# Flamingo block on eight cores: where the zero-point sums come from, and the order of the down product's halves

## The chip, the cores and the metric

The kernel runs on the 8 cores of one Trainium2 chip. Core b computes batch entry b; no core talks to another. The metric is the device time in microseconds (us) of the slowest core; medians over runs are compared.

## The reference

Per batch entry, x and ctx are 128 tokens by 512 features. First a small cross attention, then a feed-forward block whose three weight matrices are stored as 4-bit words:

```
x  = x + tanh(g_xattn) * attention(ctx, ctx, layernorm(x))
Wd = scales[g_idx[k], n] * (w4[k, n] - (z4[g_idx[k], n] + 1))      # the same for gate, up and down
h  = silu(xf @ Wg) * (xf @ Wu)                                      # xf = layernorm(x), 512 -> 1376
x  = x + tanh(g_ffn) * (h @ Wd)                                     # 1376 -> 512
```

Gate and up have 4 groups of input rows with a scale and a zero point per column; down has 10 groups. The term `- (z4 + 1) * scale` depends on the row only through its group. So it can leave the weights: for each token the inputs are summed by group, and the sums (4 per token for gate, 4 for up, 10 for down) are multiplied by a small table of zero points times scales. The kernel does it so.

## The kernel before, in words

Everything is float32 with tokens in the 128 partitions. The 1376 hidden columns are three chunks c = 0, 1, 2 of 352, 512 and 512 columns. Each engine (TensorE or PE, VectorE or DVE, ScalarE or ACT, GpSimd or POOL, SyncE or SP) runs its own list, written out by hand; they meet at semaphores.

- **Weights.** For each tile of 128 input rows, PE spreads the scales over the rows by a one-hot matrix into a ring of four PSUM banks (`gather`, L662 and L658). DVE multiplies word minus centre with it (`weight(n)`, L430), for chunks 0 and 1 and seven tiles of down. For chunk 2 and four tiles of down ("late"), ACT copies scales and words to SBUF (L571, L581) and POOL multiplies them (`form_late`, L346, two SBUF inputs).
- **Gate and up.** 24 jobs j, each one matmul of a tile of the turned input `x2T` with a weight tile (`project(j)`, L680); a PSUM bank gathers four of them. Jobs of chunk 0 are j = 0 to 7 (gate at even j, up at odd), chunk 1 has 8 to 15, chunk 2 has 16 to 23. Behind some jobs stand the gathers for later weights: gathers 12 to 15 behind job 7, gathers 16 to 19 behind job 9. A gather may overwrite a ring bank once the weight made from it four gathers earlier is formed: gather 17 waits for `weight(11)`.
- **Sums of x.** Behind job 5, `sum_tokens` (L687) multiplies the one-hot tile `hot_sum` (stationary, its 128 columns are the one-hots repeated) with `x2T`, four matmuls. The result stands group by token. DVE copies it (`sum_split(0)`, L467) and splits it into bfloat16 parts (`sum_split(1)` and `(2)`, L470, two SBUF inputs). `zeros_part` (L696) multiplies them with the zero table into the gate and up banks.
- **Hidden.** ACT takes tanh of the gate bank (`gate_tanh`, L589), DVE forms the hidden chunk (L441, L459), PE turns it (`turn_hidden`, L709), and ACT copies it to `hiddenT` (`copy_hidden`, L594).
- **Down.** 11 tiles i of 128 rows: 0 to 2 from chunk 0, 3 to 6 from chunk 1, 7 to 10 from chunk 2. `project_down` (L729) multiplies tile i of `hiddenT` with one or both halves (256 columns each) of weight tile i, into two PSUM banks. Before each chunk's tiles `sum_down` (L718) multiplies the one-hots (`hot_down_sum`) with `hiddenT`: 3, 4 and 4 matmuls. DVE splits the result (L478, L481), and `zeros_part_down` (L737) adds it, once for each half. DVE adds the residual half by half (L555), and SP and ACT store the halves.

A float32 matmul stands as two records in the profile, a turn (transpose) as one.

Of the kernel before, what the change touches and what calls it, by code (L numbers as in the profile page):

```python
# [29 lines left out]
P = 128  # L30
D = 512
# [74 lines left out]
def build_program():  # L106
# [14 lines left out]
    with ExitStack() as stack:  # L121
# [19 lines left out]
        w_gu = [sb(f"w_gu{c}", [P, 2, KT, WIDTH[c]], F32) for c in range(3)]  # L141
        late_words = sb("late_words", [P, LATE, D], BF16)
        w_down = sb("w_down", [P, DT, D], F32)
# [18 lines left out]
        hot_sum = sb("hot_sum", [P, KT, P], F32)  # L162
        hot_down_sum = sb("hot_down_sum", [P, DT, DOWN_SUM_ROWS], F32)
# [18 lines left out]
        down_ps = [psum[:, bank, 0:HALF] for bank in (2, 3)]  # L182
# [33 lines left out]
        def table_place(c, gu):  # L216
# [26 lines left out]
        (summed, sums_split, projected, tanh_made, gated_made, hidden_made, hidden_cleared, hidden_turned, hiddenT_copied,  # L243
         down_summed, down_sums_split, down_done, y_made) = (sem(n) for n in (
             "summed", "sums_split", "projected", "tanh_made", "gated_made", "hidden_made", "hidden_cleared", "hidden_turned",
             "hiddenT_copied", "down_summed", "down_sums_split", "down_done", "y_made"))
# [3 lines left out]
        @block.sync  # L250
        def _(sp):
            sp.dma_start(ctx_order[:, :], ctx_order_in).then_inc(ctx_order_loaded, 16)
            sp.dma_start(x_order[:, :], x_order_in).then_inc(x_order_loaded, 16)
            sp.dma_start(consts[:, :], consts_in).then_inc(consts_loaded, 16)
            sp.dma_start(ints[:, :], ints_in).then_inc(ints_loaded, 16)
            sp.dma_start(scale_parts[:, 0, :], scales_in).then_inc(scales_loaded, 16)
            for c in range(3):
                sp.dma_start(words[c][:, :, :], words_in[c]).then_inc(words_loaded[c], 16)
            sp.dma_start(down_words[:, :, :], down_in).then_inc(down_loaded, 16)
            sp.wait_ge(y_made, 1)  # L260
            sp.dma_start(out[:, 0:HALF], y[:, 0:HALF]).then_inc(stored, 16)
            sp.wait_ge(stored, 32)

        @block.gpsimd
        def _(pool):
# [86 lines left out]
            for copy in range(2):  # L352
                pool.tensor_copy(hot_down_sum[:, :, copy * PARTS * GD:(copy + 1) * PARTS * GD], hot_down[:, 0:DT, 0:PARTS * GD]).then_inc(hot_down_sum_made, 1)
            for i in range(DIRECT, DT):
                form_late(late_of(3, 0, i), w_down[:, i, :])

        @block.vector
        def _(dve):
# [55 lines left out]
            def weight(n):  # L414

                if n < LATE_JOBS:
                    c, gu, t = jobs[n]
                    if gu == 0 and t == 0:
                        dve.wait_ge(unpacked, c + 1)
                    tile, source, byte = w_gu[c][:, gu, t, 0:WIDTH[c]], words[c][:, gu, :], t  # L420
                    scale = gather_bank(gather_of(c, gu, t))[:, 0:WIDTH[c]]
                else:
                    c, gu, t = 3, 0, n - LATE_JOBS
                    slot, byte = DOWN_WORDS[t]
                    if t == 0:
                        dve.wait_ge(unpacked, 6)
                    tile, source = w_down[:, t, :], down_words[:, slot, :]
# [34 lines left out]

            def sum_split(n):

                if n == 0:
                    dve.wait_ge(summed, 1)
                    dve.tensor_copy(sum_left[:, 0, :], sums_ps).then_inc(sums_split, 1)  # L467
                else:
                    dve.wait_ge(sums_split, n)
                    dve.scalar_tensor_tensor(out=sum_left[:, n, :], in0=high_half(sum_left[:, n - 1, :]),  # L470
                                             scalar=consts[:, C_LEFT_GU + n - 1:C_LEFT_GU + n],
                                             in1=sum_left[:, n - 1, :], op0=ALU.mult, op1=ALU.add).then_inc(sums_split, 1)

            def down_sum_split(n):

                if n == 0:
                    dve.wait_ge(down_summed, 1)
# [54 lines left out]
            for n in range(8, 10):  # L532
                weight(n)
            sum_split(0)
            weight(10)
# [14 lines left out]
            form_hidden(2)  # L550
            for n in range(3):
                down_sum_split(n)
            for half in range(2):
                dve.wait_ge(down_done, half + 1)
                dve.scalar_tensor_tensor(out=y[:, half * HALF:(half + 1) * HALF], in0=down_ps[half],  # L555
                                         scalar=tanhs[:, 1:2], in1=x2[:, half * HALF:(half + 1) * HALF],
                                         op0=ALU.mult, op1=ALU.add).then_inc(y_made, 1)

        @block.scalar
        def _(act):  # L560
# [7 lines left out]
            def copy_scales(c, gu, t):  # L568
                act.wait_ge(gathered, gather_of(c, gu, t) + 1)
                to = w_gu[c][:, gu, t, :] if c == 2 else w_down[:, t, :]  # L570
# [64 lines left out]
            act.dma_start(out[:, HALF:D], y[:, HALF:D]).then_inc(stored, 16)  # L635

        @block.tensor
        def _(pe):
# [26 lines left out]
            def project(j):  # L665
# [14 lines left out]
                pe.matmul(psum[:, acc_bank(c, gu), 0:WIDTH[c]], x2T[:, t, :], w_gu[c][:, gu, t, :], start=(t == 0), stop=False)  # L680

            def sum_tokens():

                pe.wait_ge(hot_sum_made, 2)
                pe.wait_ge(x2_made, 1)
                for t in range(KT):
                    mm = pe.matmul(sums_ps, hot_sum[:, t, :], x2T[:, t, :], start=(t == 0), stop=(t == KT - 1))  # L687
                mm.then_inc(summed, 1)

            def zeros_part(c, gu):  # L690

                if (c, gu) == (0, 0):
# [4 lines left out]
                          start=False, stop=True, tile_position=(rows.start, 0)).then_inc(projected, 1)  # L697
# [14 lines left out]
            def sum_down(c):  # L712

                pe.wait_ge(hiddenT_copied, c + 1)
                pe.wait_ge(hot_down_sum_made, 2)
                pe.wait_ge(w_formed, formed_of(3, 0, DIRECT - 1) + 1)
                for i in range(FIRST_DOWN[c], FIRST_DOWN[c] + DOWN_TILES[c]):
                    mm = pe.matmul(down_sums_ps, hot_down_sum[:, i, :], hiddenT[:, i, :], start=(i == 0), stop=(i == DT - 1))  # L718
                if c == 2:
                    mm.then_inc(down_summed, 1)  # L720

            def project_down(i, halves):

                if i < DIRECT:
                    pe.wait_ge(w_formed, formed_of(3, 0, i) + 1)
                else:
                    pe.wait_ge(late_formed, late_of(3, 0, i) + 1)
                for half in halves:
                    mm = pe.matmul(down_ps[half], hiddenT[:, i, :], w_down[:, i, half * HALF:(half + 1) * HALF], start=(i == 0), stop=(i == DT - 1))  # L729
                    if i == DT - 1:  # L730
                        mm.then_inc(down_done, 1)

            def zeros_part_down(half):

                if half == 0:
                    pe.wait_ge(down_sums_split, 3)
                pe.matmul(down_ps[half], high_half(down_sum_left[:, 2, :]), zero_table[0:DOWN_SUM_ROWS, 1, half * HALF:(half + 1) * HALF],  # L737
                          start=False, stop=False)
# [61 lines left out]
            for j in range(GU_JOBS):  # L800
                project(j)
                if j in (1, 4, 7, 9, 11, 13, 16, 19):
# [11 lines left out]
                if j == 5:  # L814
                    sum_tokens()
# [10 lines left out]
            for c in range(2):  # L826
                sum_down(c)
                for i in range(FIRST_DOWN[c], FIRST_DOWN[c] + DOWN_TILES[c]):
                    project_down(i, range(2))
                    if i == 4:  # L830
                        turn_hidden(2)
            sum_down(2)

            for i in range(FIRST_DOWN[2], DT - 1):
                project_down(i, (0,))
            project_down(FIRST_DOWN[2], (1,))
            zeros_part_down(0)
            project_down(DT - 1, (0,))
            for i in range(FIRST_DOWN[2] + 1, DT - 1):
                project_down(i, (1,))  # L840
            zeros_part_down(1)
            project_down(DT - 1, (1,))

# [84 lines left out]
```

## Time and profile before

| | |
|---|---|
| median of 3 runs | 61.19 us (61.03 to 61.19) |
| the profiled execution | 61.08 us |
| its slowest core, first to last instruction (span) | 59.5 us (core 7; the others 58.5 to 59.5) |
| PE busy | 53.5 us, 90% of the span |
| DVE, ACT, POOL busy | 34.6, 23.7, 27.3 us |

Some 1.6 us of the device time lie outside the span. Busy time is an average over stages. To see what sets the time, one follows the chain that ended last, and in each stage looks for the engine that does not wait. In a timeline row the start and the length are in us from the span's start; a row can hold several instructions (x4). Ends of matmuls are modelled: an end lies up to about 0.3 us behind the start of the next matmul.

### The profile page before, as it was taken

What the parts mean: (1) busy time and instruction counts of PE and PEld (TensorE: products, weight loads), DVE (VectorE), ACT (ScalarE), POOL (GpSimd) and SP (SyncE); (2) the same over time, 40 slices, a digit from 0 to 9 for tenths busy, and PEclk for the clock granted to TensorE, in tenths of its full rate; (3) what the DMA queues carried; (4) which work ended last, traced back from release to release, by engine and by line L of the source; (5) the groups of instructions that cost most, each with busy time, mean ns of one, the idle gap of its engine ahead of it and who ended that gap; (6) DMA issues with size and microseconds to landing.
All of it is one profiled execution on the core that took longest, in us unless ns stands there. A gap on an engine that the chain in (4) does not pass through costs nothing.

```text
span 59.5 us, 1044 instructions; the slowest of 8 cores (58.5 to 59.5 us)
## 1 busy us (share of the span) xinstructions
PE 53.5 (90%) x263; PEld 31.6 (53%) x263; DVE 34.6 (58%) x67; ACT 23.7 (40%) x45; POOL 27.3 (46%) x55
## 2 busy tenths in 40 slices
PE   0999949789999999989999999999999999999910
PEld 0668828674466663132432252452776889776500
DVE  1008952799999995994597979796047000060330
ACT  1800461672032896949599993002250004000000
POOL 2990160598791569795939999940000000000000
PEclk9999999999999999999999999999999999999996
DMA  0597899894000000000000000000000000000022
GB/s 0 139 262 142 236 294 286 278 344 198 6 11 0 0 6 0 0 0 6 0 0 0 0 0 0 11 0 0 0 0 0 0 0 0 0 0 0 0 88 88
DMA packets 1589, 3.56 MB, mean 60 GB/s; under 512 B 304, under 2 KB 816, under 8 KB 1456
## 3 DMA queue, kind: packets, MB, share of 16 engines
q1 hardware_dynamic: 1440, 3.38, 20.2%
q10 hardware_dynamic: 144, 0.13, 0.6%
q8 instruction: 2, 0.03, 0.2%
q14 instruction: 3, 0.02, 0.2%
HBM read 3.24 MB, written 0.26 MB: 59 GB/s over the span
## 4 chain that ended last, share of the span: by engine, by line
PE 83%; DVE 6%; issue 3%; ACT 1%; DVEq 0%; ACTq 0%
PE psum L680 31%; PE psum L729 18%; PE psum L702 8%; PE psum L718 5%; PE psum L662 4%; PE psum L709 2%; PE psum L775 2%; PE psum L792 2%; PE psum L797 2%; DVE sum_left L470 2%; PE psum L658 2%; PE psum L696 2%; PE psum L687 1%; PE psum L764 1%; DVE probs L515 1%
## 5 line engine op out<-in xcount | busy, mean ns | idle before, releaser
L680 PE MATMUL psum<-w_gu,x2T 128*128 128x512 f32 (+1 forms) x48 | 21.6, 569 | 0.0
L680 PEld LDWEIGHTS psum<-w_gu,x2T 128*128 128x128 f32 x48 | 8.1, 189 | 6.7 <-issue 5.8
L729 PE MATMUL psum<-w_down,hiddenT 128*128 128x256 f32 x44 | 11.0, 391 | 0.0
L346 POOL TENSOR_TENSOR w_gu<-late_words,w_gu 128x512 f32<-128x512 bf16 x8 | 9.2, 1173 | 2.3 <-ACT late_words L581 2.3
L430 DVE SCALAR_TENSOR_TENSOR w_gu<-words,psum 128x352 f32<-128x352 uint8 (+1 forms) x16 | 8.8, 595 | 2.3 <-PE psum L662 2.3
L729 PEld LDWEIGHTS psum<-w_down,hiddenT 128*128 128x128 f32 x44 | 7.9, 189 | 1.6 <-issue 0.5
L702 PE MATMUL psum<-warm 128*128 128x256 bf16 x22 | 5.1, 415 | 1.6 <-DVE warm L486 1.6
L594 ACT ACTIVATE hiddenT<-psum 128x512 f32<-128x512 f32 (+1 forms) x3 | 1.7, 563 | 11.8 <-PE psum L709 11.8
L571 ACT ACTIVATE w_gu<-psum 128x512 f32<-128x512 f32 x8 | 4.3, 597 | 2.1 <-PE psum L662 2.1
L581 ACT ACTIVATE late_words<-words 128x512 bf16<-128x512 uint8 x8 | 4.6, 638 | 0.0
L346 POOL TENSOR_TENSOR w_down<-late_words,w_down 128x512 f32<-128x512 bf16 x4 | 4.5, 1164 | 0.1
L702 PEld LDWEIGHTS psum<-warm 128*128 128x128 bf16 x22 | 3.1, 143 | 2.8 <-issue 1.6
L430 DVE SCALAR_TENSOR_TENSOR w_down<-down_words,psum 128x512 f32<-128x512 uint8 x7 | 4.3, 678 | 0.4 <-PE psum L658 0.4
L478 DVE COPY down_sum_left<-psum 60x128 f32<-60x128 f32 x1 | 0.3, 284 | 6.3 <-PE psum L718 6.3
L441 DVE SCALAR_TENSOR_TENSOR gated<-tanh_g,psum 128x512 f32<-128x512 f32 (+1 forms) x3 | 1.9, 627 | 2.9 <-ACT tanh_g L589 2.9
L662 PE MATMUL psum<-table,pick_gu 32*128 32x512 bf16 (+1 forms) x24 | 3.2, 359 | 0.2 <-DVE w_gu L430 0.2
L566 ACT ACTIVATE table<-psum 128x512 bf16<-128x512 bf16 x3 | 1.7, 597 | 3.6 <-PE psum L756 3.6
L718 PE MATMUL psum<-hiddenT,hot_down_sum 128*60 128x128 f32 x22 | 3.0, 279 | 0.0
L718 PEld LDWEIGHTS psum<-hiddenT,hot_down_sum 128*60 128x60 f32 x22 | 2.3, 132 | 0.8 <-issue 0.8
L662 PEld LDWEIGHTS psum<-table,pick_gu 32*128 32x128 bf16 x24 | 0.9, 91 | 3.4 <-issue 3.0
L459 DVE SCALAR_TENSOR_TENSOR hidden<-gated,small,psum 128x512 f32<-128x512 f32 x2 | 2.3, 1141 | 0.6 <-DVE gated L441 0.6
L408 DVE TENSOR_SCALAR down_words<-down_words,ints 128x512 int32<-128x512 int32 (+1 forms) x3 | 2.6, 904 | 0.0
(103 smaller groups left out, 68.2 us busy)
## 6 DMA issues: line engine op xcount, KB each, us to landing
words<-words_in SPq DMA_DIRECT2D x2, 512.0 KB, 7.5
down_words<-down_in SPq DMA_DIRECT2D x1, 1024.0 KB, 10.6
words<-words_in SPq DMA_DIRECT2D x1, 352.0 KB, 5.1
ctx_order<-ctx_order_in SPq DMA_DIRECT2D x1, 256.0 KB, 3.4
x_order<-x_order_in SPq DMA_DIRECT2D x1, 256.0 KB, 3.3
out<-y SPq DMA_DIRECT2D x1, 128.0 KB, 1.7
out<-y ACTq DMA_DIRECT2D x1, 128.0 KB, 1.8
scale_parts<-scales_in SPq DMA_DIRECT2D x1, 124.0 KB, 4.4
```

The source lines that it names most:

```text
L346: pool.tensor_tensor(tile, late_words[:, n, :], tile, ALU.mult).then_inc(late_formed, 1)
L408: dve.tensor_scalar(tile, tile, ints[:, shift:shift + 1], ints[:, I_NIBBLES:I_NIBBLES + 1], ALU.logical_shift_right, ALU.bitwise_and).then ...
L430: dve.scalar_tensor_tensor(out=tile, in0=source.bitcast(U8).rearrange("p (n t) -> p n t", t=4)[:, :, byte], scalar=-CENTRE, in1=scale, op0 ...
L441: dve.scalar_tensor_tensor(out=gated[:, c % 2, 0:WIDTH[c]], in0=tanh_g[:, c % 2, 0:WIDTH[c]], scalar=1.0, in1=psum[:, acc_bank(c, 0), 0:WI ...
L459: dve.scalar_tensor_tensor(out=hidden[:, FIRST_DOWN[c]:FIRST_DOWN[c] + KT, :].rearrange("p t (h r) -> p t h r", h=2), in0=gate.rearrange(o ...
L571: act.activation(to, gather_bank(gather_of(c, gu, t)), ACT.Copy).then_inc(scales_copied, 1)
L581: act.activation(late_words[:, late_of(c, gu, t), :], source.bitcast(U8).rearrange("p (n t) -> p n t", t=4)[:, :, byte], ACT.Copy, bias=-C ...
L662: pe.matmul(gather_bank(n)[:, 0:WIDTH[c]], pick_gu[rows, t, :], table[rows, slot, 0:WIDTH[c]], start=True, stop=True, tile_position=(rows. ...
L680: pe.matmul(psum[:, acc_bank(c, gu), 0:WIDTH[c]], x2T[:, t, :], w_gu[c][:, gu, t, :], start=(t == 0), stop=False)
L702: pe.matmul(psum[:, 4, 0:2 * P], warm[:, 0:P], warm[:, :], start=True, stop=True)
L718: mm = pe.matmul(down_sums_ps, hot_down_sum[:, i, :], hiddenT[:, i, :], start=(i == 0), stop=(i == DT - 1))
L729: mm = pe.matmul(down_ps[half], hiddenT[:, i, :], w_down[:, i, half * HALF:(half + 1) * HALF], start=(i == 0), stop=(i == DT - 1))
```

## The change

It makes the sums for the zero points in another way. For gate and up, the 8 one-hot columns (4 of gate, 4 of up) are appended to the gate tiles of chunk 0: `w_gu[0]` gets 360 columns in place of 352, and the four gate jobs of chunk 0 (j = 0, 2, 4, 6) leave the sums, token by group, in columns 352 to 359 of their bank. DVE copies them twice into `sums` (128 columns by repetition), PE turns `sums` behind job 7, and the splits go on as before. `sum_tokens` is gone. For down, 10 one-hot columns are appended to every weight tile, the second half's matmul has 266 columns, and `sum_down` is gone; DVE copies the sums, PE turns them. For the second half to be complete early, the second halves of tiles 3 to 10 stand ahead of the first halves of these tiles. ACT takes the tanh of chunk 2 ahead of the copy of hidden chunk 1. The halves of the output are finished and stored in the other order.

```diff
@@ gpsimd
-            for copy in range(2):
-                pool.tensor_copy(hot_sum[:, :, copy * 2 * ROWS:(copy + 1) * 2 * ROWS],
-                                 hot_gu[:, :, :, :].rearrange("p t m r -> p t (m r)")).then_inc(hot_sum_made, 1)
+            pool.tensor_copy(w_gu[0][:, 0, :, SHORT:SHORT + 2 * GI].rearrange("p t (m g) -> p t m g", m=2), hot_gu[:, :, :, 0:GI]).then_inc(hot_sum_made, 1)
...
-            for copy in range(2):
-                pool.tensor_copy(hot_down_sum[:, :, copy * PARTS * GD:(copy + 1) * PARTS * GD], hot_down[:, 0:DT, 0:PARTS * GD]).then_inc(hot_down_sum_made, 1)
+            pool.tensor_copy(w_down[:, :, D:D + GD], hot_down[:, 0:DT, 0:GD]).then_inc(hot_down_sum_made, 1)
@@ vector
+            def copy_sums():
+                dve.wait_ge(summed, 1)
+                for copy in range(2):
+                    dve.tensor_copy(sums[:, copy * 2 * ROWS:(copy + 1) * 2 * ROWS].rearrange("p (m c g) -> p m c g", m=2, g=GI),
+                                    psum[:, acc_bank(0, 0), SHORT:SHORT + 2 * GI].rearrange("p (m g) -> p m g", m=2).unsqueeze(2).broadcast_to([P, 2, ROWS // GI, GI])).then_inc(sums_copied, 1)
+
+            def copy_down_sums():
+                dve.wait_ge(down_summed, 1)
+                dve.tensor_copy(down_sums[:, :].rearrange("p (c g) -> p c g", g=GD),
+                                down_ps[1][:, HALF:HALF + GD].unsqueeze(1).broadcast_to([P, COMBOS, GD])).then_inc(down_sums_copied, 1)
...
-            for n in range(8, 10):
-                weight(n)
+            copy_sums()
+            weight(8)
             sum_split(0)
+            weight(9)
             weight(10)
             sum_split(1)
             weight(11)
...
             form_hidden(2)
+            copy_down_sums()
             for n in range(3):
                 down_sum_split(n)
-            for half in range(2):
-                dve.wait_ge(down_done, half + 1)
+            for half in (1, 0):
+                dve.wait_ge(down_done, 2 - half)
@@ scalar
-            for c in range(2):
-                copy_hidden(c)
+            copy_hidden(0)
             gate_tanh(2)
+            copy_hidden(1)
             copy_hidden(2)
@@ tensor
-            def sum_tokens():
-
-                pe.wait_ge(hot_sum_made, 2)
+            def turn_sums():
+
+                pe.wait_ge(sums_copied, 2)
                 pe.wait_ge(x2_made, 1)
-                for t in range(KT):
-                    mm = pe.matmul(sums_ps, hot_sum[:, t, :], x2T[:, t, :], start=(t == 0), stop=(t == KT - 1))
-                mm.then_inc(summed, 1)
+                pe.transpose(sums_ps, sums[:, :], ident[:, :]).then_inc(sums_turned, 1)
...
-            def sum_down(c):
...
-                for i in range(FIRST_DOWN[c], FIRST_DOWN[c] + DOWN_TILES[c]):
-                    mm = pe.matmul(down_sums_ps, hot_down_sum[:, i, :], hiddenT[:, i, :], start=(i == 0), stop=(i == DT - 1))
+            def turn_down_sums():
+
+                pe.wait_ge(down_sums_copied, 1)
+                pe.transpose(down_sums_ps, down_sums[:, :], ident[:, :]).then_inc(down_sums_turned, 1)
...
             for j in range(GU_JOBS):
                 project(j)
+                if j == 7:
+                    turn_sums()
...
-                if j == 5:
-                    sum_tokens()
...
+            pe.wait_ge(hiddenT_copied, 1)
+            for i in range(FIRST_DOWN[1]):
+                project_down(i, range(2))
+            pe.wait_ge(hiddenT_copied, 2)
+            for i in range(FIRST_DOWN[1], FIRST_DOWN[2]):
+                project_down(i, (1,))
+                if i == FIRST_DOWN[1]:
+                    turn_hidden(2)
+            pe.wait_ge(hiddenT_copied, 3)
+            for i in range(FIRST_DOWN[2], DT):
+                project_down(i, (1,))
+            project_down(FIRST_DOWN[1], (0,))
+            turn_down_sums()
+            for i in range(FIRST_DOWN[1] + 1, DT - 2):
                 project_down(i, (0,))
+            zeros_part_down(1)
+            project_down(DT - 2, (0,))
+            project_down(DT - 1, (0,))
             zeros_part_down(0)
```

How the lists stand now. First VectorE's list from the second statistics on, before the change (`words` are unpacked, `w_gu<-words,psum` is a weight, `sum_left` a split):

```order
L408 TENSOR_SCALAR words<-words,ints 128x1024 x2
L430 SCALAR_TENSOR_TENSOR w_gu<-words,psum 128x512 x2
L467 COPY sum_left<-psum 128x128
L430 SCALAR_TENSOR_TENSOR w_gu<-words,psum 128x512
L470 SCALAR_TENSOR_TENSOR sum_left<-sum_left,consts 128x128
L430 SCALAR_TENSOR_TENSOR w_gu<-words,psum 128x512
L470 SCALAR_TENSOR_TENSOR sum_left<-sum_left,consts 128x128
```

The same place of the changed kernel:

```order
L405 TENSOR_SCALAR words<-words,ints 128x1024 x2
L463 COPY sums<-psum 128x64 x2
L427 SCALAR_TENSOR_TENSOR w_gu<-words,psum 128x512
L475 COPY sum_left<-psum 128x128
L427 SCALAR_TENSOR_TENSOR w_gu<-words,psum 128x512 x2
L478 SCALAR_TENSOR_TENSOR sum_left<-sum_left,consts 128x128
L427 SCALAR_TENSOR_TENSOR w_gu<-words,psum 128x512
L478 SCALAR_TENSOR_TENSOR sum_left<-sum_left,consts 128x128
```

Two copies came in ahead of weight 8, and the first split moved ahead of weight 9.

TensorE's list around jobs 5 to 9, before (`w_gu,x2T` is a job, `table,pick_gu` a gather):

```order
L680 MATMUL psum<-w_gu,x2T 128x352
L687 MATMUL psum<-x2T,hot_sum 128x128 x4
L680 MATMUL psum<-w_gu,x2T 128x352 x2
L662 MATMUL psum<-table,pick_gu 128x512 x4
L680 MATMUL psum<-w_gu,x2T 128x512 x2
L662 MATMUL psum<-table,pick_gu 128x512 x4
```

and after:

```order
L698 MATMUL psum<-w_gu,x2T 128x352
L693 MATMUL psum<-w_gu,x2T 128x360
L698 MATMUL psum<-w_gu,x2T 128x352
L704 MATMUL psum<-ident,sums 128x128
L672 MATMUL psum<-table,pick_gu 128x512 x4
L698 MATMUL psum<-w_gu,x2T 128x512 x2
L672 MATMUL psum<-table,pick_gu 128x512 x4
```

Four matmuls behind job 5 are gone, and one turn stands behind job 7, ahead of gathers 12 to 15.

TensorE's list from the turn of hidden chunk 1 to the end, before:

```order
L709 MATMUL psum<-ident,hidden 128x128 x4
L718 MATMUL psum<-hiddenT,hot_down_sum 60x128 x3
L729 MATMUL psum<-w_down,hiddenT 128x256 x6
L718 MATMUL psum<-hiddenT,hot_down_sum 60x128 x4
L729 MATMUL psum<-w_down,hiddenT 128x256 x4
L709 MATMUL psum<-ident,hidden 128x128 x4
L729 MATMUL psum<-w_down,hiddenT 128x256 x4
L718 MATMUL psum<-hiddenT,hot_down_sum 60x128 x4
L729 MATMUL psum<-w_down,hiddenT 128x256 x4
L737 MATMUL psum<-zero_table,down_sum_left 128x256
L729 MATMUL psum<-w_down,hiddenT 128x256 x3
L737 MATMUL psum<-zero_table,down_sum_left 128x256
```

(one more L729 ends it), and after, from the last of the six matmuls of tiles 0 to 2:

```order
L743 MATMUL psum<-w_down,hiddenT 128x266 x2
L725 MATMUL psum<-ident,hidden 128x128 x4
L743 MATMUL psum<-w_down,hiddenT 128x266 x7
L743 MATMUL psum<-w_down,hiddenT 128x256
L731 MATMUL psum<-ident,down_sums 60x128
L743 MATMUL psum<-w_down,hiddenT 128x256 x5
L750 MATMUL psum<-zero_table,down_sum_left 128x256
L743 MATMUL psum<-w_down,hiddenT 128x256 x2
L750 MATMUL psum<-zero_table,down_sum_left 128x256
```

The three groups of L718 are gone, the 266 column halves come in one run, the turn of the sums stands one matmul behind it, and a short L750 ends the list in place of a long matmul.

## Rows read from the trace of the kernel before

**Rows 1.** Busy time of each engine by stage (us from the span's start).

```profile
core 7: us, PE busy (x) PEld busy (x) DVE busy (x) ACT busy (x) POOL busy (x), PEclk, DMA share, GB/s
7.40:8.90 1.50, 0.66 (x6) 0.45 (x5) 0.75 (x2) 0.98 (x3) 1.00 (x2) 1.00 1.09 294
...
25.44:42.62 17.18, 17.18 (x60) 6.43 (x61) 13.16 (x20) 9.86 (x19) 12.13 (x12) 1.00 0.01 1
42.62:56.81 14.19, 14.18 (x73) 10.75 (x72) 3.28 (x6) 1.77 (x3) 0.00 (x0) 1.00 0.01 5
```

**Rows 2.** Chain that ended last, around jobs 5 to 10: start, us, what.

```profile
20.56 0.89 PE psum L687 x8
...
23.66 1.03 DVE sum_left L470
24.70 0.61 DVE w_gu L430
...
25.44 0.66 PE psum L662 x3
```

**Rows 3.** The same chain, from the down product to the end.

```profile
42.62 0.80 PE psum L718 x6
43.42 2.79 PE psum L729 x12
46.20 1.01 PE psum L718 x8
47.22 1.92 PE psum L729 x8
49.14 0.44 PE psum L709 x4
49.58 1.73 PE psum L729 x8
...
54.25 0.21 PE psum L737
54.46 1.49 PE psum L729 x6
...
56.17 0.64 PE psum L729 x2
...
56.90 0.48 DVE y L555
```

**Rows 4.** Timeline of POOL, one multiplication of a late tile a row.

```profile
22.26 1.17 POOL L346 TENSOR_TENSOR w_gu<-late_words,w_gu 128x512 f32<-128x512 bf16 x1 [0.23 <-ACT late_words L581]
23.38 1.17 POOL L346 TENSOR_TENSOR w_gu<-late_words,w_gu 128x512 f32<-128x512 bf16 x1
24.92 1.17 POOL L346 TENSOR_TENSOR w_gu<-late_words,w_gu 128x512 f32<-128x512 bf16 x1 [0.37 <-ACT late_words L581]
26.04 1.22 POOL L346 TENSOR_TENSOR w_gu<-late_words,w_gu 128x512 f32<-128x512 bf16 x1
```

**Rows 5.** Timeline of DVE in the same stretch: the two splits.

```profile
23.66 1.03 DVE L470 SCALAR_TENSOR_TENSOR sum_left<-sum_left,consts 128x128 f32<-128x128 bf16 x1
25.22 1.01 DVE L470 SCALAR_TENSOR_TENSOR sum_left<-sum_left,consts 128x128 f32<-128x128 bf16 x1
```

**Rows 6.** Groups on DVE: the split and the copy of the down sums.

```profile
L481 DVE SCALAR_TENSOR_TENSOR down_sum_left<-down_sum_left,consts 60x128 f32<-60x128 bf16 x2 | 0.7, 344 | 0.2
L478 DVE COPY down_sum_left<-psum 60x128 f32<-60x128 f32 x1 | 0.3, 284 | 6.3 <-PE psum L718 6.3
```

**Rows 7.** Timeline of ACT and DVE: hidden chunk 1 copied, chunk 2 formed.

```profile
42.72 0.60 ACT L594 ACTIVATE hiddenT<-psum 128x512 f32<-128x512 f32 x1 [2.13 <-PE psum L709]
43.21 0.68 ACT L589 ACTIVATE tanh_g<-psum,small 128x512 f32<-128x512 f32 x1
...
45.01 1.14 DVE L459 SCALAR_TENSOR_TENSOR hidden<-gated,small,psum 128x512 f32<-128x512 f32 x1 [0.32 <-DVE gated L441]
```

More of the change, by code:

```diff
@@ L140, in build_program @@
         down_words = sb("down_words", [P, 4, D], I32)
-        w_gu = [sb(f"w_gu{c}", [P, 2, KT, WIDTH[c]], F32) for c in range(3)]
+        w_gu = [sb(f"w_gu{c}", [P, 2, KT, WIDTH[c] + (2 * GI if c == 0 else 0)], F32) for c in range(3)]
         late_words = sb("late_words", [P, LATE, D], BF16)
-        w_down = sb("w_down", [P, DT, D], F32)
+        w_down = sb("w_down", [P, DT, D + GD], F32)
         ident = sb("ident", [P, P], F32)
@@ L161, in build_program @@
         down_sum_left = sb("down_sum_left", [DOWN_SUM_ROWS, 3, P], F32)
-        hot_sum = sb("hot_sum", [P, KT, P], F32)
-        hot_down_sum = sb("hot_down_sum", [P, DT, DOWN_SUM_ROWS], F32)
+        sums = sb("sums", [P, P], F32)
+        down_sums = sb("down_sums", [P, DOWN_SUM_ROWS], F32)
         warm = sb("warm", [P, 2 * P], BF16)
@@ L181, in build_program @@
         zero_table_ps = psum[:, 2].bitcast(BF16).rearrange("p (s n) -> p s n", s=2)
-        down_ps = [psum[:, bank, 0:HALF] for bank in (2, 3)]
+        down_ps = [psum[:, 2, 0:HALF], psum[:, 3, 0:HALF + GD]]
         sums_ps = psum[:, 3, 0:P]
@@ L260, in _ @@
             sp.wait_ge(y_made, 1)
-            sp.dma_start(out[:, 0:HALF], y[:, 0:HALF]).then_inc(stored, 16)
+            sp.dma_start(out[:, HALF:D], y[:, HALF:D]).then_inc(stored, 16)
             sp.wait_ge(stored, 32)
@@ L426, in weight @@
                         dve.wait_ge(unpacked, 6)
-                    tile, source = w_down[:, t, :], down_words[:, slot, :]
+                    tile, source = w_down[:, t, 0:D], down_words[:, slot, :]
                     scale = gather_bank(gather_of(c, gu, t))
@@ L476, in down_sum_split @@
                 if n == 0:
-                    dve.wait_ge(down_summed, 1)
+                    dve.wait_ge(down_sums_turned, 1)
                     dve.tensor_copy(down_sum_left[:, 0, :], down_sums_ps).then_inc(down_sums_split, 1)
@@ L550, in _ @@
             form_hidden(2)
+            copy_down_sums()
             for n in range(3):
                 down_sum_split(n)
-            for half in range(2):
-                dve.wait_ge(down_done, half + 1)
-                dve.scalar_tensor_tensor(out=y[:, half * HALF:(half + 1) * HALF], in0=down_ps[half],
+            for half in (1, 0):
+                dve.wait_ge(down_done, 2 - half)
+                dve.scalar_tensor_tensor(out=y[:, half * HALF:(half + 1) * HALF], in0=down_ps[half][:, 0:HALF],
                                          scalar=tanhs[:, 1:2], in1=x2[:, half * HALF:(half + 1) * HALF],
@@ L679, in project @@
                     pe.wait_ge(w_formed, j + 1)
-                pe.matmul(psum[:, acc_bank(c, gu), 0:WIDTH[c]], x2T[:, t, :], w_gu[c][:, gu, t, :], start=(t == 0), stop=False)
-            def sum_tokens():
-                pe.wait_ge(hot_sum_made, 2)
+                if (c, gu, t) == (0, 0, 0):
+                    pe.wait_ge(hot_sum_made, 1)
+                if (c, gu) == (0, 0):
+                    mm = pe.matmul(psum[:, acc_bank(c, gu), 0:SHORT + 2 * GI], x2T[:, t, :], w_gu[c][:, gu, t, :], start=(t == 0), stop=(t == KT - 1),
+                                   skip_group_check=True)
+                    if t == KT - 1:
+                        mm.then_inc(summed, 1)
+                else:
+                    pe.matmul(psum[:, acc_bank(c, gu), 0:WIDTH[c]], x2T[:, t, :], w_gu[c][:, gu, t, 0:WIDTH[c]], start=(t == 0), stop=False)
+            def turn_sums():
+                pe.wait_ge(sums_copied, 2)
                 pe.wait_ge(x2_made, 1)
-                for t in range(KT):
-                    mm = pe.matmul(sums_ps, hot_sum[:, t, :], x2T[:, t, :], start=(t == 0), stop=(t == KT - 1))
-                mm.then_inc(summed, 1)
+                pe.transpose(sums_ps, sums[:, :], ident[:, :]).then_inc(sums_turned, 1)
             def zeros_part(c, gu):
@@ L696, in zeros_part @@
                 pe.matmul(psum[:, acc_bank(c, gu), 0:WIDTH[c]], high_half(sum_left[:, 2, :])[rows, :], zero_table[rows, slot, 0:WIDTH[c]],
-                          start=False, stop=True, tile_position=(rows.start, 0)).then_inc(projected, 1)
+                          start=False, stop=True, tile_position=(rows.start, 0), skip_group_check=(c, gu) == (0, 0)).then_inc(projected, 1)
             def keep_busy(many):
@@ L727, in project_down @@
                     pe.wait_ge(late_formed, late_of(3, 0, i) + 1)
+                if i == 0:
+                    pe.wait_ge(hot_down_sum_made, 1)
                 for half in halves:
-                    mm = pe.matmul(down_ps[half], hiddenT[:, i, :], w_down[:, i, half * HALF:(half + 1) * HALF], start=(i == 0), stop=(i == DT - 1))
-                    if i == DT - 1:
-                        mm.then_inc(down_done, 1)
+                    columns = slice(0, HALF) if half == 0 else slice(HALF, D + GD)
+                    mm = pe.matmul(down_ps[half], hiddenT[:, i, :], w_down[:, i, columns], start=(i == 0), stop=(i == DT - 1), skip_group_check=True)
+                    if (i, half) == (DT - 1, 1):
+                        mm.then_inc(down_summed, 1)
             def zeros_part_down(half):
[L735 to L738, printed above, removed]
+                pe.wait_ge(down_sums_split, 3)
+                pe.matmul(down_ps[half][:, 0:HALF], high_half(down_sum_left[:, 2, :]), zero_table[0:DOWN_SUM_ROWS, 1, half * HALF:(half + 1) * HALF],
+                          start=False, stop=True, skip_group_check=True).then_inc(down_done, 1)
             def turn_zero_table():
```

35 lines of the change are left out of this document (8 added, 27 removed).

## The prediction, made before the changed kernel ran

> **What bounds the kernel now.** I read first the busy times by stage. TensorE is busy without a gap from 25.44 to 56.81 us (17.18 of 17.18, then 14.18 of 14.19) at a granted clock of 1.00, its upper level of 2.4 GHz [rows 1]. POOL does nothing in the second stretch, DVE is busy for 3.28 us and ACT for 1.77 us. So behind 25.44 what TensorE no longer does comes off the time, as long as no new wait takes its place.
>
> Then the chain that ended last. It runs on TensorE nearly all the way. The place where it leaves TensorE around the change is 23.1 to 25.4: it goes over a split of DVE (1.03 us from 23.66), over weight 11 (to 25.31), and comes back with gather 17 at 25.44 [rows 2]. `sum_tokens` (0.89 us from 20.56) stands ahead of this place, the down sums behind it. The two halves of the change are therefore priced apart: the first by what DVE and POOL do, the second by TensorE's own records.
>
> **The down product.** All from the chain [rows 3].
>
> - Removed: the 22 records of `sum_down`, 0.80 + 1.01 and, for the third visit, as long as the second, 1.01 = 2.82 us.
> - Removed with them: a loss at each return. Behind a turn, without a return from L718, eight records of 256 columns take 1.73 us, 0.216 each. The eight behind L718 take 1.92: 0.19 more. The twelve take 2.79 where 12 x 0.216 is 2.59: 0.20 more. Two of the three returns go (chunk 1 and 2): 0.38. The first stays, since a wait of TensorE still stands there.
> - `zeros_part_down` stays twice. Its first visit costs 0.21 and, behind it, 1.49 - 6 x 0.216 = 0.19. The second visit costs 0.21 and 0.64 - 2 x 0.216 = 0.21, which includes the long modelled end of the last float32 record. In the changed order the second one is last and short: that 0.21 goes.
> - Added: 10 columns on 22 records. The price of a column lies between (0.216 - 0.126) / 128 = 0.0007 us, with 0.126 = 1.01 / 8 for 128 columns, and 0.216 / 256 = 0.0008. I take 0.0008: 0.18 us.
> - Added: the turn of the sums. Its record costs 0.11 (0.44 / 4). It must wait for the copy on DVE, for which only one tile's first half (two records, 0.43) is left as cover. The way is: last matmul's modelled end to DVE 0.1; the copy 0.2 to 0.28 (the nearest is the copy of 60 x 128 from PSUM, 0.28 [rows 6]); DVE's end to TensorE 0.13 (25.31 to 25.44 [rows 2]), and the load of the turn's stationary operand. The modelled end lies some 0.16 behind the next start, so the way takes about 0.7 and stands 0.25 us beyond its cover. With the record and the usual gap behind it I take 0.45. The bounds are 0.11 (all hidden) and 0.9 (no cover).
> - Added: a wait of TensorE for the copy of hidden chunk 2 between tiles 6 and 7, where `sum_down` had its own. 0.1, by half of a return.
>
> Sum: 2.82 + 0.38 + 0.21 - 0.18 - 0.45 - 0.1 = 2.7 us. Between 2.2 and 3.0 by the bounds.
>
> Does anything now come late? Measured from 42.62: tiles 0 to 2 end at 45.45, tile 3's second half at 45.9, where the turn of chunk 2 stands. Hidden chunk 2 was ready at 46.15 (45.01 + 1.14), 0.25 too late [rows 7]. But the tanh moves ahead of the copy of chunk 1: that copy held it from 42.72 to 43.21, so the hidden chunk comes 0.5 us earlier or more, at 45.65 at the latest. It is in time, by 0.25 us. The copy of chunk 1, now behind a tanh of 0.68, ends at about 43.4; tile 3 needs it at 45.4. The turn ends at 46.4, the copy of chunk 2 (0.60) at about 47.2, and TensorE comes to tile 7 at 46.35 + 6 x 0.224 = 47.7. The splits of DVE (0.28 and twice 0.34 to 0.45 [rows 6]) end 1.3 us behind the turn. TensorE has ten records (2.16) ahead of the first `zeros_part_down`, so that cover is 0.8 us deep. The last piece is the same as before: a short matmul, the residual (0.48 from 56.90 [rows 3]) and the store. The first store goes out earlier, and is hidden as before.
>
> **The gate and up sums.** On TensorE 0.89 goes [rows 2], and 0.11 for the turn and 8 records of 8 columns (0.05) come: by its own records it is 0.7 us ahead at gather 12. What it waits for at gather 17 is weight 11, and this does not move:
>
> - DVE. Before, weights 8 and 9 are done when gather 12 opens weight 10, and the first long split begins at 23.66. Now DVE has unpacked at 20.9, but `copy_sums` waits for job 6, whose matmul ends at about 21.2. The two copies take 0.15 to 0.2 each from start to start, three weights 0.61 each [rows 2], split 0 about 0.2; the turn through TensorE (as above, 0.5 to 0.6 from the last copy) is hidden by weight 8 but for 0.1. So 21.3 + 0.3 + 1.83 + 0.2 + 0.1 = 23.7: the long split begins when it began before.
> - POOL. The split has two SBUF inputs of 128 columns and takes 1.03 us [rows 5], while its sister on the down sums, with POOL at rest, takes 0.34 [rows 6]. The row of POOL says why: its multiplication from 23.38 ends at 24.55, and the split ends at 24.69. The second split, begun at 25.22, ends at 26.23, and POOL's operation from 24.92 ends at 26.09 [rows 4, 5]. Both end 0.14 behind the POOL operation in which they began, and the POOL operation begun meanwhile takes 1.22 in place of 1.17. DVE waits for POOL's operation to end, and gets in between two.
>
> So the end of the first long split is POOL's, 24.69, for any begin between about 23.35 and 24.5. POOL's operations hang on ACT and on gathers 10 and 11, which stand ahead of the change. Weight 11 then ends at 25.3 and gather 17 starts at 25.44, as before. The 0.7 us turn into a pause of TensorE. **Gain of this half: 0**, and no loss while DVE slips by less than 0.85 us.
>
> The Trainium skill says the same of the pair (SBUF — State Buffer, Who interferes with whom): a VectorE instruction with two SBUF inputs and a GpSimd instruction that reads SBUF exclude each other for the whole instruction, and the second to come waits. By that rule, the trace agrees: 1.03 against 0.34. The sum made without it would be the 0.7 us of TensorE's records more.
>
> The one-hot columns' copies on POOL are smaller than what they replace, and stand well ahead of job 0 and of the down product: nothing. The 360 and 522 column rows of the weight tiles cost nothing that any row shows.
>
> Total: 61.08 - 2.7 = 58.4 for the profiled execution. Against the median of 61.19, 0.11 above it, 58.5. I keep 58.5.
>
> **The rivals.**
>
> 1. *The split slips through.* If DVE's long split begins before about 23.35, it gets in at 23.43, between POOL's two operations, and ends by 23.6. Weight 11 ends at 24.2 and gather 17 comes 1.1 us earlier; all behind it is TensorE's. Time 57.4. For it: DVE is only some 0.35 us too late by my sum, and each copy is an estimate. Against it: the sum would have to be wrong by that on the one side. 10%.
> 2. *One POOL operation later.* If the split begins behind 24.5, it meets the next multiplication and ends 1.2 us later: 59.7. It needs 0.85 us of slip. 7%.
> 3. *The down order waits.* Hidden chunk 2 or its copy is late by more than its 0.25 and 0.5 us, or the sums' way is unhidden: 0.4 to 1.2 us given back, 59.3. For it: these margins are the smallest of the plan. 10%.
> 4. *Not faster: 266 columns cost more than columns.* If a float32 record of 266 columns, whose weight tile rows now begin at multiples of 522 elements, does not stream at 0.0008 us a column but needs a second piece, it would cost up to twice its 0.216. The point from which it decides is 2.7 / 22 = 0.12 us more a record, 0.35 us in place of 0.224; at twice it is 22 x 0.2 = 4.4 us, 62.9. For it nothing but the lack of such a row; against it that 128 and 256 columns stand in one line with little left over. 3%.
> 5. *The clock.* TensorE now pauses for about a microsecond before 25.44. If the granted clock fell to its lower level of 1.2 GHz, each microsecond of work there would take one more: 63.5 if five microseconds of work fell under it, and the gain would be gone from 2.7 on. Against it: from 7.40 to 8.90 TensorE was busy for 0.66 of 1.50 us, and the clock stayed at 1.00 [rows 1]. 2%. The Trainium skill (TensorE: Matmul & The Clock Gate, HAM oscillation) warns that pauses bring the clock down.
>
> The forecast itself has 65%; the rest of 3% is for what I don't see.
>
> **How the numbers follow.** The likeliest case gives 58.5, from 58.1 to 58.9 by its bounds. With rivals 1 and 3 the range is 57.2 to 59.4 and holds some 82%; 2, 4 and parts of 3 and 5 lie outside. A measurement of this kernel tells about 0.3% (0.2 us) from no change. Faster by more than that: 95% (the forecast, rivals 1, 2 and 3, half of 5 and most of the rest). Within it 1%, slower 4%.
>
> **What the profile after would show.** Gather 17 again at about 25.4, with TensorE idle for about 1 us before it; the first long split at 23.7, of about 1 us, with its end 0.14 behind a POOL operation. The 266 column records 0.224 us apart. The turn of hidden chunk 2 without a wait, hidden chunk 2 at 45.6 or before; the turn of the down sums with a wait of 0.2 to 0.3; no wait at the first `zeros_part_down`; TensorE's end at about 54.2. I am wrong if gather 17 moves, if a record of 266 columns takes more than 0.24, or if TensorE idles behind 25.44 for more than half a microsecond in all.

## The result, and the profile after

| | before | changed |
|---|---|---|
| median | 61.19 us (61.03 to 61.19, 4 runs) | 58.19 us (58.05 to 58.25, 4 runs) |
| ratio | 1 | 0.952, 95% interval 0.950 to 0.954 |
| span of the slowest core | 59.5 us | 56.7 us (core 1; the others 55.7 to 56.4) |

3.0 us came off, where 2.7 were forecast. The down product first. These are the pieces of the chain that ended last, in the changed kernel (start, us, what); before, the same stretch is [rows 3].

```profile
42.25 0.59 PE psum L725 x4
42.84 3.09 PE psum L743 x14
45.93 0.44 PE psum L725 x4
46.37 3.57 PE psum L743 x16
49.95 0.04 issue
49.98 0.27 PE psum L731
50.25 2.25 PE psum L743 x10
52.51 0.21 PE psum L750
52.72 1.06 PE psum L743 x4
53.78 0.23 PE psum L750
...
54.10 0.48 DVE y L565
```

The sums' matmuls are gone. The first run of `project_down` has 14 records, 6 of 256 and 8 of 266 columns: 3.09 us is 6 x 0.216 + 8 x 0.224. The run behind the turn of hidden chunk 2 has 14 of 266 and 2 of 256: 3.57, again without any remainder. The turn of the sums (L731) stands 0.04 behind the modelled end of its cover. From start to start the wait is 0.20 us: the last record of the cover starts at 49.57 and, at 0.216, would let the next one in at 49.78; L731 starts at 49.98.

Measured from job 10 on (the first job behind gathers 16 to 19) to the last residual, before took 56.90 - 26.04 = 30.86 us and the changed kernel 54.10 - 26.25 = 27.85. That is 3.01 us, the whole gain. From job 5 to job 10 it is 6.34 us before (19.70 to 26.04 in its timeline) and 6.40 after (19.85 to 26.25). The gate and up half of the change brought nothing.

Why not, is to be seen in the timelines around jobs 5 to 10 (start, length, what; in brackets the idle time before and who ended it). Before, on TensorE and DVE:

```profile
19.70 0.86 PE L680 MATMUL psum<-w_gu,x2T 128*128 128x352 f32 x2
...
22.57 0.40 PE L662 MATMUL psum<-table,pick_gu 32*128 32x512 bf16 x4
...
26.04 1.13 PE L680 MATMUL psum<-w_gu,x2T 128*128 128x512 f32 x2
```

```profile
20.77 1.28 DVE L430 SCALAR_TENSOR_TENSOR w_gu<-words,psum 128x512 f32<-128x512 uint8 x2
```

TensorE in the changed kernel:

```profile
19.85 0.86 PE L698 MATMUL psum<-w_gu,x2T 128*128 128x352 f32 x2
...
22.02 0.30 PE L704 MATMUL psum<-ident,sums 128*128 128x128 f32 x1
22.51 0.37 PE L672 MATMUL psum<-table,pick_gu 32*128 32x512 bf16 x1 [0.19 <-DVE w_gu L427]
23.46 0.62 PE L672 MATMUL psum<-table,pick_gu 32*128 32x512 bf16 x3 [0.57 <-DVE w_gu L427]
24.01 1.98 PE L698 MATMUL psum<-w_gu,x2T 128*128 128x512 f32 x4
25.93 0.40 PE L672 MATMUL psum<-table,pick_gu 32*128 32x512 bf16 x4
26.25 0.70 PE L698 MATMUL psum<-w_gu,x2T 128*128 128x512 f32 x1
```

And in DVE's and POOL's:

```profile
21.42 0.35 DVE L463 COPY sums<-psum 128x64 f32<-128x64 f32 x2 [0.44 <-PE psum L693]
21.69 0.68 DVE L427 SCALAR_TENSOR_TENSOR w_gu<-words,psum 128x512 f32<-128x512 uint8 x1
22.43 0.29 DVE L475 COPY sum_left<-psum 128x128 f32<-128x128 f32 x1
22.64 1.27 DVE L427 SCALAR_TENSOR_TENSOR w_gu<-words,psum 128x512 f32<-128x512 uint8 x2
23.83 1.01 DVE L478 SCALAR_TENSOR_TENSOR sum_left<-sum_left,consts 128x128 f32<-128x128 bf16 x1
24.76 0.67 DVE L427 SCALAR_TENSOR_TENSOR w_gu<-words,psum 128x512 f32<-128x512 uint8 x1
```

```profile
23.52 1.16 POOL L344 TENSOR_TENSOR w_gu<-late_words,w_gu 128x512 f32<-128x512 bf16 x1
```

Gathers 12 and 13 do not start when TensorE is free, but when DVE lets them: gather 12 overwrites the ring bank of weight 8, gather 13 that of weight 9. Before, DVE formed both by 22.05, ahead of the sums. Now `copy_sums`, which waits for job 6 until 21.42, stands ahead of weight 8, and split 0, which waits for the turn, ahead of weight 9. Gather 13 starts at 23.46. Counted from job 5, gather 12 comes 0.21 earlier than before (2.66 and 2.87 us) and gather 13 0.74 later (3.61 and 2.87). Jobs 8 and 9 follow, and gathers 16 to 19 come at 25.93 in one go, without any wait. Weight 11 had been formed by 25.43. The first long split does wait for POOL (23.83 to 24.84, POOL's operation ends at 24.68), but nothing waits for it any more.

### The profile page after: what moved, and what is told of

Its sections match the earlier page's. It is cut to its first block, busy times and chain, and to the rows that moved or that the text cites. A ratio compares the mean times of both kernels' runs of the same rounds, so it can differ in the third digit from the quotient of the medians.

```text
span 56.7 us, 993 instructions; the slowest of 8 cores (55.7 to 56.7 us)
## 1 busy us (share of the span) xinstructions
PE 50.0 (88%) x235; PEld 28.8 (51%) x235; DVE 34.3 (60%) x70; ACT 23.6 (42%) x45; POOL 26.0 (46%) x53
## 4 chain that ended last, share of the span: by engine, by line
PE 82%; DVE 7%; issue 3%; ACT 2%; DVEq 0%; ACTq 0%
PE psum L698 30%; PE psum L743 18%; PE psum L718 9%; PE psum L693 4%; PE psum L672 4%; PE psum L725 2%; DVE w_gu L427 2%; PE psum L788 2%; PE psum L805 2%; PE psum L810 2%; PE psum L668 2%; PE psum L712 2%; PE psum L777 2%; DVE probs L523 1%; PE psum L782 1%
## 5 line engine op out<-in xcount | busy, mean ns | idle before, releaser
L698 PE MATMUL psum<-w_gu,x2T 128*128 128x512 f32 (+1 forms) x40 | 19.2, 589 | 0.0
L743 PE MATMUL psum<-w_down,hiddenT 128*128 128x256 f32 (+1 forms) x44 | 10.5, 387 | 0.0
L698 PEld LDWEIGHTS psum<-w_gu,x2T 128*128 128x128 f32 x40 | 6.8, 189 | 6.0 <-issue 5.3
L718 PE MATMUL psum<-warm 128*128 128x256 bf16 x22 | 5.1, 415 | 1.6 <-DVE warm L494 1.6
L718 PEld LDWEIGHTS psum<-warm 128*128 128x128 bf16 x22 | 3.1, 143 | 2.8 <-issue 1.6
L693 PE MATMUL psum<-w_gu,x2T 128*128 128x360 f32 x8 | 3.1, 473 | 0.0
L599 ACT ACTIVATE tanh_g<-psum,small 128x512 f32<-128x512 f32 (+1 forms) x3 | 1.9, 645 | 1.7 <-PE psum L712 1.7
L357 DVE BATCH_NORM_STATS2 stats<-ctx_order 128x6 f32<-128x512 f32 x1 | 0.7, 694 | 3.0 <-DMA ctx_order<-ctx_order_in 3.0
```

Of the source, the lines that this page charges most:

```text
L599: act.activation(tanh_g[:, c % 2, 0:WIDTH[c]], psum[:, acc_bank(c, 0), 0:WIDTH[c]], ACT.Tanh, scale=tanh_scale).then_inc(tanh_made, 1)
L693: mm = pe.matmul(psum[:, acc_bank(c, gu), 0:SHORT + 2 * GI], x2T[:, t, :], w_gu[c][:, gu, t, :], start=(t == 0), stop=(t == KT - 1), skip_ ...
L718: pe.matmul(psum[:, 4, 0:2 * P], warm[:, 0:P], warm[:, :], start=True, stop=True)
```

## The experiments

"After" in the texts below is the changed kernel. All times are medians of runs on the same chip as runs of before, whose medians were 61.09 to 61.13 us.

**The gate and up half alone, and the down half alone.** The first has only the parts of the diff on `w_gu[0]`, `sums`, `copy_sums` and `turn_sums`, the second only the rest.

> Before, with only the gate and up half of the change (one-hot columns on the gate tiles of chunk 0, copy_sums, the turn behind job 7; sum_tokens gone). Theory A, of the profile after: TensorE has 0.7 us less to do here, but gathers 12 and 13 overwrite the ring banks of weights 8 and 9, and these weights now stand behind copy_sums and split 0, so all of it turns into waits and job 10 starts when it did: 61.2 us, within 0.2 of before. Rival B, records count: the 0.7 us come off, 60.5. Rival C, the two halves share the gain: some value between.

> Before, with only the down half of the change (one-hot columns on the down tiles, new order of the halves, tanh of chunk 2 ahead of the copy of chunk 1). Theory A: the whole gain of 3.0 us is here, 58.2. Rival B: 0.7 us of it belong to the gate and up half, 58.9.

Measured: 61.12 us, ratio 1.002 (0.9995 to 1.004), and 57.99 us, ratio 0.951 (0.948 to 0.954). The gate and up half alone makes no difference, the down half alone makes all of it. The timeline of the first has the waits of the changed kernel, at gathers 12 and 13:

```profile
22.20 0.37 PE L667 MATMUL psum<-table,pick_gu 32*128 32x512 bf16 x1 [0.19 <-DVE w_gu L428]
23.15 0.62 PE L667 MATMUL psum<-table,pick_gu 32*128 32x512 bf16 x3 [0.58 <-DVE w_gu L428]
```

**No POOL operation beside the splits, in the changed kernel.**

```diff
             def form_late(n, tile):
+                if n == 0:
+                    pool.wait_ge(sums_split, 3)
                 pool.wait_ge(late_words_centred, n + 1)
```

> The changed kernel, with POOL's first multiplication of a late tile waiting until DVE has made all three splits of the gate and up sums, so that no POOL operation runs beside a split. The prediction's theory: weight 11, behind a split that waits for POOL's operation, is what gather 17 waits for; then the first long split takes 0.34 in place of 1.0 and the kernel gains 0.6 to 0.7 us, 57.5. Theory A: both splits take 0.34, weight 11 is formed 0.6 us earlier, and nothing comes of it, since TensorE is at gather 17 only at 25.9 by way of weight 9 and jobs 8 and 9: 58.2. If neither split gets shorter, POOL was not what held it.

Measured: 58.09 us, ratio 0.952 (0.949 to 0.954), the changed kernel's own. The splits did get short:

```profile
23.72 0.34 DVE L480 SCALAR_TENSOR_TENSOR sum_left<-sum_left,consts 128x128 f32<-128x128 bf16 x1
23.98 0.68 DVE L429 SCALAR_TENSOR_TENSOR w_gu<-words,psum 128x512 f32<-128x512 uint8 x1
```

Weight 11 is done at 24.66, some 0.7 us earlier, and the time stays. So the long split is not on the path of the changed kernel.

**The same edit in the kernel before.**

> The kernel before, with POOL's first multiplication of a late tile waiting until DVE has made all three splits of the gate and up sums. In the trace of before the chain ran over the long split and weight 11 to gather 17. If POOL's operation is what makes a split last 1.0 us, both last 0.34 here, weight 11 is formed 0.7 us earlier, gathers 16 to 19 run in one go and the kernel gains 0.7 to 0.9 us: 60.3. Rival: the split is slow for its operands, not for POOL, and the time stays at 61.1 (or rises, since POOL's weights come 2.4 us later).

Measured: 60.36 us, ratio 0.988 (0.985 to 0.992), 0.74 us off. DVE, then TensorE:

```profile
23.65 0.35 DVE L472 SCALAR_TENSOR_TENSOR sum_left<-sum_left,consts 128x128 f32<-128x128 bf16 x1
23.91 0.68 DVE L432 SCALAR_TENSOR_TENSOR w_gu<-words,psum 128x512 f32<-128x512 uint8 x1
```

```profile
24.79 0.61 PE L664 MATMUL psum<-table,pick_gu 32*128 32x512 bf16 x4
25.33 1.12 PE L682 MATMUL psum<-w_gu,x2T 128*128 128x512 f32 x2
```

The same instruction with the same operands takes 0.35 in place of 1.03, once POOL is at rest, and from job 5 to job 10 it is 5.65 us (19.68 to 25.33) in place of 6.34. In the kernel before, the long split did set gather 17. The prediction's mechanism is real; the change had taken it off the path.

**Weights 8 and 9 first** (the fourth run of the expectations). The changed kernel, with DVE's list and the place of the turn altered. Weight 11 also moves, ahead of the first long split:

```diff
+            weight(8)
+            weight(9)
             copy_sums()
-            weight(8)
-            sum_split(0)
-            weight(9)
             weight(10)
+            sum_split(0)
+            weight(11)
             sum_split(1)
-            weight(11)
             sum_split(2)
...
                 project(j)
-                if j == 7:
-                    turn_sums()
...
                         gather(n)
+                if j == 7:
+                    turn_sums()
```

> The changed kernel in another order: DVE forms weights 8 and 9 ahead of copy_sums, weight 10 ahead of split 0 and weight 11 ahead of the first long split; TensorE turns the sums behind gathers 12 to 15 instead of ahead of them. Theory A: gathers 12 and 13 find their banks free at 22.3, and job 10 starts about 1.0 us earlier (25.2 in place of 26.25 on the slowest core): 57.2. The prediction's theory alone (the long split holds weight 11): 0.5 to 1.0, since weight 11 no longer stands behind it. If something else bounds this stage (the turn, job 9's wait for split 0), 58.0 to 58.3.

Measured: 57.19 us, ratio 0.935 (0.931 to 0.938), and when run again 57.28, 0.936 (0.933 to 0.939): 0.9 to 1.0 us below the changed kernel. TensorE, then DVE's weights 8 and 9:

```profile
19.21 0.86 PE L698 MATMUL psum<-w_gu,x2T 128*128 128x352 f32 x2
...
21.20 1.19 PE L672 MATMUL psum<-table,pick_gu 32*128 32x512 bf16 x4
22.33 0.33 PE L704 MATMUL psum<-ident,sums 128*128 128x128 f32 x1
22.50 1.95 PE L698 MATMUL psum<-w_gu,x2T 128*128 128x512 f32 x4
24.38 0.39 PE L672 MATMUL psum<-table,pick_gu 32*128 32x512 bf16 x4
24.70 1.12 PE L698 MATMUL psum<-w_gu,x2T 128*128 128x512 f32 x2
```

```profile
20.25 1.28 DVE L427 SCALAR_TENSOR_TENSOR w_gu<-words,psum 128x512 f32<-128x512 uint8 x2
```

From job 5 to job 10 it is now 5.49 us in place of 6.40. This gain the gate and up half had in it. It is not all of the wait: gathers 12 to 15 still take 1.19 us where gathers 16 to 19 take 0.39, as gather 13 starts at 21.68 only, 0.15 behind the end of weight 9 at 21.53.

**The same, with weight 11 behind the first long split.** The order of weights 8 to 10 and of the turn is the one just shown; only weight 11 goes back.

```diff
             sum_split(0)
-            weight(11)
             sum_split(1)
+            weight(11)
             sum_split(2)
```

> The reordered kernel of the fourth run (weights 8 and 9 ahead of copy_sums, turn behind gathers 12 to 15), but with weight 11 behind the first long split, as in the kernel before. Theory: with the ring's wait gone, the split that waits for POOL's operation is what gather 17 waits for, so 0.7 to 0.9 us of the gain are given back: 58.0. If only the ring's wait (weights 8 and 9) ever mattered, 57.2. If the split slips in between two POOL operations (it begins within 0.1 us of that point), also 57.2.

Measured: 58.13 us, ratio 0.953 (0.949 to 0.956). All of the 0.9 us is given back. DVE and TensorE:

```profile
23.73 1.04 DVE L478 SCALAR_TENSOR_TENSOR sum_left<-sum_left,consts 128x128 f32<-128x128 bf16 x1
24.69 0.68 DVE L427 SCALAR_TENSOR_TENSOR w_gu<-words,psum 128x512 f32<-128x512 uint8 x1
25.29 0.74 DVE L478 SCALAR_TENSOR_TENSOR sum_left<-sum_left,consts 128x128 f32<-128x128 bf16 x1
```

```profile
24.93 0.39 PE L672 MATMUL psum<-table,pick_gu 32*128 32x512 bf16 x1
25.52 0.64 PE L672 MATMUL psum<-table,pick_gu 32*128 32x512 bf16 x3 [0.20 <-DVE w_gu L427]
26.09 1.13 PE L698 MATMUL psum<-w_gu,x2T 128*128 128x512 f32 x2
```

Once gathers 12 and 13 wait no longer for `copy_sums` and split 0, gather 17 waits for weight 11, as before. From job 5 to job 10 it is 6.31 us (19.78 to 26.09), against 6.40 in the changed kernel. So two waits lay one behind the other, and each alone puts job 10 at nearly the same place. To remove either alone brings nothing: the short split did not, with the ring's wait left, and this run does not, with the split's wait left.

**Job 8 ahead of the turn.** A further step from the kernel with weights 8 and 9 first, with TensorE's order gather 12, job 8, turn, gathers 13 to 15, job 9.

> The reordered kernel of the fourth run, with TensorE's list changed once more: gather 12, job 8, the turn of the sums, gathers 13 to 15, job 9. In the fourth run's trace gathers 12 to 15 take 1.19 us in place of 0.39, since gather 13 waits for weight 9 and gather 14 for ACT's copy. Theory: job 8 (0.86) covers that wait; job 9 then waits about 0.3 for split 0, and 0.4 to 0.5 come off: 56.75. Rival: the wait only moves to job 9 or to the zeros part behind job 10 (its splits stand behind two POOL operations), 57.2.

Measured: 57.37 us, ratio 0.937 (0.934 to 0.940), no gain on the 0.936 of the kernel that it started from. The rival holds: job 9 overwrites the bank in which the turned sums stand, and now waits for their copy. The expectation also names ACT's copy as what gather 14 waited for in the fourth run; in that trace the copy had ended at 21.06, before gather 13 began.

```profile
23.08 0.27 PE L704 MATMUL psum<-ident,sums 128*128 128x128 f32 x1
...
24.00 1.10 PE L698 MATMUL psum<-w_gu,x2T 128*128 128x512 f32 x2 [0.33 <-DVE sum_left L475]
```

**The tanh behind the copy.** Two lines of ACT's list swapped back in the changed kernel.

```diff
             copy_hidden(0)
-            gate_tanh(2)
             copy_hidden(1)
+            gate_tanh(2)
             copy_hidden(2)
```

> The changed kernel with the tanh of chunk 2 behind the copy of hidden chunk 1, as before. By the trace of the changed kernel TensorE reaches the turn of hidden chunk 2 at 45.65 on the slowest core, and hidden chunk 2 would be ready at 46.4: a wait of 0.7 us, 58.8. By the prediction's margins it would be 0.25 late, 58.4. Rival: ACT's order doesn't matter, 58.1.

Measured: 59.05 us, ratio 0.967 (0.964 to 0.970), 0.86 us above the changed kernel. Hidden chunk 2 is ready at 46.21, and TensorE waits for it:

```profile
45.08 1.13 DVE L456 SCALAR_TENSOR_TENSOR hidden<-gated,small,psum 128x512 f32<-128x512 f32 x1 [0.32 <-DVE gated L438]
```

```profile
46.47 0.63 PE L725 MATMUL psum<-ident,hidden 128*128 128x128 f32 x4 [0.67 <-DVE hidden L456]
```

The smallest looking edit of the change is worth over a quarter of its gain.

**Both halves of tiles 3 to 6 together.** The changed kernel with second halves ahead only for tiles 7 to 10, the turn of hidden chunk 2 behind tile 4, the turn of the sums behind the first half of tile 7, and both zeros parts at the end.

> The changed kernel with both halves of tiles 3 to 6 together, as before (second halves ahead only for tiles 7 to 10). The same matmuls, but behind the turn of the sums only three tiles' first halves (1.3 us) cover splits that take 1.7, and both zeros parts stand at the end, so the second residual waits for the first. Theory: 0.3 to 0.4 for the splits and 0.2 to 0.4 for the residual: 58.7. Rival: the order of the halves brings nothing, only the missing matmuls do: 58.1.

Measured: 58.24 us, ratio 0.954 (0.951 to 0.957). The changed kernel had 0.952. My expectation of 58.7 missed. TensorE and DVE at the end:

```profile
51.73 1.53 PE L743 MATMUL psum<-w_down,hiddenT 128*128 128x256 f32 x6
53.32 0.39 PE L750 MATMUL psum<-zero_table,down_sum_left 60*128 60x256 bf16 x2
```

```profile
52.38 0.79 DVE L489 SCALAR_TENSOR_TENSOR down_sum_left<-down_sum_left,consts 60x128 f32<-60x128 bf16 x2
53.69 0.88 DVE L565 SCALAR_TENSOR_TENSOR y<-psum,tanhs,x 128x256 f32<-128x256 f32 x2 [0.52 <-PE psum L750]
```

The second residual stands behind the first on DVE: it begins 0.40 behind it (53.69 and 54.09), 0.65 behind the start of TensorE's last record, where the changed kernel has 0.39 (53.71 to 54.10). But the splits are waited for only by some 0.1, and with the zeros parts side by side TensorE is spared the 0.2 behind the first one. The early second halves of tiles 3 to 6 are worth 0.1 us at most, within what these runs tell.

## Why the prediction was right, and where it was not

The time (58.5, measured 58.19), its sign and the share of the two halves came out. Step by step:

- *The down product's records.* Right. A record of 266 columns takes (3.57 - 2 x 0.216) / 14 = 0.224, as forecast, so rival 4 is out. The third visit of `sum_down`, which the sum took to be as long as the second, was 1.01 in the chain of the kernel before.
- *The loss at a return.* Mis-sized. I kept 0.20 for the first return, since a wait of TensorE still stands there, and 0.1 for the wait between tiles 6 and 7. Both are 0: the runs of 14 and 16 records have no remainder. The waits are there in the program, but were satisfied, so it was not the wait instruction that cost 0.20.
- *The turn of the sums.* 0.45 was forecast; 0.04 of wait, 0.27 of record and 0.09 behind it (2.25 - 10 x 0.216) are 0.40. With the 0.30 above this makes 2.68 + 0.30 + 0.05 = 3.03, measured 3.01. So the sum of the terms closes.
- *Hidden chunk 2 in time.* Right, and thin: ready at 45.40 (44.26 + 1.14) against 45.62, where TensorE begins to load for its turn. Rival 3 named this place. With the old ACT order the prediction had it 0.25 late; TensorE idled 0.67. Of the difference 0.20 is the loss at the first return, which was not there, so that TensorE came earlier. The rest is the way from DVE's end to TensorE's start (46.21 to 46.47, 0.26 us), which the margin left out.

```profile
44.26 1.14 DVE L456 SCALAR_TENSOR_TENSOR hidden<-gated,small,psum 128x512 f32<-128x512 f32 x1 [0.32 <-DVE gated L438]
45.62 0.51 PEld L725 LDWEIGHTS psum<-ident,hidden 128*128 128x128 f32 x4
```

- *The gate and up half brings nothing.* The size was right, the step failed. I wrote that TensorE is 0.7 us ahead at gather 12 and waits at gather 17 for weight 11. It is ahead by 0.21 only at gather 12 and behind by 0.74 at gather 13: these gathers wait for weights 8 and 9, which the change moved behind `copy_sums` and split 0. The prediction said that it would be wrong if gather 17 moved, and gather 17 did: it comes 6.08 us behind job 5 (25.93) in place of 5.74 (25.44), and finds nothing to wait for. I had both moves before me in VectorE's list, and the ring's rule in the description of the kernel, and used the rule for gather 17 alone. The run with POOL at rest shows that the split held nothing in the changed kernel, and the runs with weights 8 and 9 first, with weight 11 ahead of the split and behind it, show that both waits had to go. That the size came out at 0 all the same is luck: the ring's wait happened to end within 0.1 us of the split's (6.40 and 6.31 from job 5 to job 10).
- *The split and POOL.* Right as a mechanism: 1.0 beside POOL's operation, 0.34 without it, in both kernels, and the kernel before gains 0.74 us when it is cleared. That VectorE with two SBUF inputs and a reading GpSimd operation exclude each other is what the Trainium skill states (SBUF — State Buffer, Who interferes with whom), and the trace agrees. In the changed kernel it was a second lock behind the first. Rival 1, a split that slips through, would have brought nothing: the run with POOL at rest has a short split and the same time. Rival 2, a split that ends 1.2 us later, would still have cost time, since weight 11 would then come at about 26.6 (25.43 + 1.2, an estimate), behind gather 16 at 25.93; no run tried it.
- *The clock.* TensorE paused for 0.9 us in all between 21.9 and 24.0, and the granted clock stayed at its upper level on all eight cores (1.000).

What stays open is why the return from `sum_down` cost 0.19 to 0.20. In the changed kernel a loss of 0.09 stands behind L731, which like L718 has 60 stationary columns, and one of 0.20 (1.06 - 4 x 0.216) behind L750. Behind turns with 128 columns there is none. Whether it is the width or the type that costs was not tried.

## What to carry to other kernels

When work is put into an in-order engine's list, price every wait of the instructions that it pushes back, not only of the one that was late before: here a ring of buffers four gathers further on turned 0.7 us of saved matmuls into waits. If a saving brings nothing, look for a second wait behind the first that ends at about the same time. With both waits out of the way the kernel gained 0.9 to 1.0 us, with either one alone nothing.

## What the runs showed of the hardware

A VectorE split with two SBUF inputs, begun during a GpSimd multiplication that also reads SBUF, ended 0.14 to 0.16 us behind it in each case shown here, and took 1.0 us where it takes 0.34 with GpSimd at rest. Its length follows from where it begins: the second split of the run with weight 11 behind, begun 0.56 us into a GpSimd multiplication (24.73 to 25.89), took 0.74 and ended 0.14 behind it as well. In the kernel before it got in between two GpSimd operations that stood one behind the other, and the second of them was then 0.05 us longer [rows 4, 5]. A copy from PSUM during such an operation was not slowed (0.29 us at 22.43 in the changed kernel, against 0.28 in the kernel before, where no such operation ran beside it).
